# Patch embedding with six pixel places instead of eight, the other two moved by DMA into spare rows

**Profiler page.** The page is one execution under the profiler, slowest core; times in us unless marked ns, Lnnn a source line. Parts: engine busy times, 40 slices in busy tenths (PEclk is TensorE's granted clock), DMA queues, the critical chain, the costliest instruction groups (busy, mean ns, idle before and its releaser), DMA issues.

```text
span 1343.3 us, 40527 instructions
## 1 busy us (share of the span) xinstructions
PE 1143.6 (85%) x13284; PEld 1066.0 (79%) x13284; DVE 937.3 (70%) x3132; ACT 765.8 (57%) x2272; POOL 783.8 (58%) x886
## 2 busy tenths in 40 slices
PE   2689999999999999999761114999999999999998
PEld 2688888888888888888651113999999999999998
DVE  3356666666666676666638887888778877887784
ACT  2466666666676766666422421555556555655564
POOL 3556656565666656566200004777777777777774
PEclk9789999999999999999855555999999999999999
DMA  8657566666656666663000002555555555555554
GB/s 174 140 137 168 143 162 156 150 159 147 165 140 166 147 157 152 155 158 98 26 19 0 0 0 74 169 167 166 168 171 168 164 167 171 169 166 167 171 169 114
DMA packets 159224, 183.44 MB, mean 137 GB/s; under 512 B 28522, under 2 KB 140660, under 8 KB 159188
## 3 DMA queue, kind: packets, MB, share of 16 engines
q1 hardware_dynamic: 134612, 107.46, 33.4%
q0 software_dynamic: 24576, 75.52, 19.3%
HBM read 158.93 MB, written 14.35 MB: 129 GB/s over the span
## 4 chain that ended last, share of the span: by engine, by line
PE 36%; issue 20%; POOL 16%; DVE 14%; DMA 8%; SPq 3%; ACT 1%; DVEq 1%; POOLq 0%; ACTq 0%
POOL arena L542 15%; DMA arena<-ffn_table,index 7%; PE ps L1244 4%; PE ps L1256 4%; PE ps L1245 3%; PE ps L1187 3%; PE ps L1189 3%; PE ps L1188 3%; PE ps L1207 3%; DVE arena L974 2%; PE ps L1210 2%; PE ps L1208 2%; PE ps L1209 2%; DVE yT_b L830 2%; PE ps L1212 2%
## 5 line engine op out<-in xcount | busy, mean ns | idle before, releaser
L542 POOL DMA_INDIRECT arena<-ffn_table,index x384 | 389.9, 1015 | 249.4 <-DVE index L1107 142.1
L1187 PE MATMUL ps<-wtok_h,work 128*98 128x192 f16 x1024 | 258.9, 253 | 28.2 <-POOL work L495 18.7
L1189 PE MATMUL ps<-wtok_h,work 128*98 128x192 f16 x1024 | 256.2, 250 | 0.0
L1188 PE MATMUL ps<-wtok_l,work 128*98 128x192 f16 x1024 | 256.2, 250 | 0.0
L495 POOL TENSOR_TENSOR work<-arena,work 128x1568 f16<-128x1568 f32 x64 | 203.5, 3180 | 35.7 <-ACT work L577 35.7
L726 ACT ACTIVATE work<-ps 128x392 f16<-128x392 f32 x192 | 95.4, 497 | 198.8 <-PE ps L1213 126.1
L1408 PE MATMUL ps<-arena,work 128*98 128x192 f16 x768 | 189.9, 247 | 2.2 <-DVE work L1129 1.3
L1410 PE MATMUL ps<-arena,work 128*98 128x192 f16 x768 | 189.0, 246 | 0.0
L1409 PE MATMUL ps<-arena,work 128*98 128x192 f16 x768 | 189.0, 246 | 0.0
L718 ACT ACTIVATE work<-ps 128x768 f16<-128x768 f16 x192 | 148.6, 809 | 13.2 <-PE ps L1381 9.0
L1187 PEld LDWEIGHTS ps<-wtok_h,work 128*98 128x98 f16 x1024 | 130.4, 127 | 29.6 <-issue 18.7
(11 more groups left out here) (222 smaller groups left out, 3578.6 us busy)
## 6 DMA issues: line engine op xcount, KB each, us to landing
arena<-in_x_dram SPq DMA_DIRECT2D x384, 196.0 KB, 3.7
resid<-fresh SPq DMA_DIRECT2D x64, 147.0 KB
out_dram<-fresh SPq DMA_DIRECT2D x64, 147.0 KB
arena<-ffn_table,index POOLq DMA_INDIRECT x384
ffn_table<-tab_rows SPq DMA_DIRECT2D x32, 144.0 KB, 3.6
wm_in<-in_L_ffn_w_mfc_dram SPq DMA_DIRECT2D x32, 72.0 KB, 3.0
wf_a<-in_L_ffn_w_proj_dram SPq DMA_DIRECT2D x32, 48.0 KB, 2.7
wf_b<-in_L_ffn_w_proj_dram SPq DMA_DIRECT2D x32, 24.0 KB, 2.5
```

Source lines behind the costliest of these rows:

```text
L542: pool.indirect_dma_start(gathered[g][:, s, :], None, table, bass.IndirectOffsetOnAxis(index[g % 2][:, s:s + 1], 0)).then_inc(rows_in[g], 16)
L1187: nc.tensor.matmul(o, x_h[0:KX, p, j // 2, half, j % 2], wtok_h[0:KX, j, :], start=(j == 0), stop=False)
L1188: nc.tensor.matmul(o, x_h[0:KX, p, j // 2, half, j % 2], wtok_l[0:KX, j, :], start=False, stop=False)
L1189: last = nc.tensor.matmul(o, x_l[0:KX, p, j // 2, half, j % 2], wtok_h[0:KX, j, :], start=False, stop=(j == JH - 1))
```

**Starting point.**

- median of 3 runs: 1345.3 us (1343.45 to 1345.41)
- the profiled execution: its own time, its span: 1345.11 us, 1343.3 us
- 300 to 500 us (first stage): TensorE, VectorE, ScalarE, GpSimd busy: 189.94, 133.68, 136.73, 124.75 us of 200
- the same stretch: granted TensorE clock, DMA share: 1.00, 0.63
- 640 to 760 us (end of the first stage, selection): TensorE busy: 56.33 of 120 us, clock 0.62
- 806 to 1343 us (third stage): TensorE, GpSimd busy: 508.94, 389.89 of 537 us

**Task.**

```python
# B=64 images, N=196 tokens, E=192 channels, 12 heads of 16
p = x.reshape(B, 3, 14, 16, 14, 16).transpose(0, 2, 4, 1, 3, 5).reshape(B, 196, 768)
h = layernorm(p @ w_tok + b_tok, gamma, beta)
u = layernorm(h)
q, k, v = split(u @ w_qkv)                  # q and k divided by their norms over the tokens
attn = q * k / (196 + q * k.sum(tokens))    # channel by channel
h = h + (v * k * attn) @ w_attn + b_attn
u = layernorm(h)
mask = topk_mask(softmax(relu(u.mean(tokens) @ w1.T) @ w2.T), 768)   # 768 of 3072 features per image
out = h + relu((u @ w_mfc.T) * mask) @ w_ffn.T
```

**Patch.** The spare rows 3 and 7 of each group of eight (32 of 128) take the last two pixels of each run of eight: three SBUF-to-SBUF DMAs per image, one per colour channel, copy both of the high and low planes there after `low_x`. The embedding then runs over six pixel places. The bias has a matmul of its own with a row of ones (its weight tile is filled at the start with the high and the low part of the bias). The weights are loaded accordingly, in 14 DMAs instead of 7. The second norm's statistics are collected one step later, and all that follows it is one step later, with another order on VectorE.

```diff
@@ -52,7 +52,8 @@
     KX = P
     STEP = P // PATCH
     ODD = STEP // 2
-    BIAS = C_IN
+    SPARE = C_IN
+    JM = 2 * C_IN
     JH = PATCH // 2
     SLOTS = K // P
     FH = F // 2
@@ -107,8 +108,12 @@
             if 6 * E <= NG * B else None
 
         w2T = [t[0:R, :, :].rearrange("p g b -> p (g b)").bitcast(F32) for t in (lo_T, hi_T)]
-        wtok_h = sb("wtok_h", [P, JH, E], F16)
-        wtok_l = sb("wtok_l", [P, JH, E], F16)
+        wtok_h = sb("wtok_h", [P, JM, E], F16)
+        wtok_l = sb("wtok_l", [P, JM, E], F16)
+        btok_in = sb("btok_in", [64, E])
+        btok = sb("btok", [P, E], F16)
+        btok_high = sb("btok_high", [64, E], F16)
+        bias_rows = sb("bias_rows", [P, HALF], F16)
         wq_ah = sb("wq_ah", [P, 3 * E], F16)
         wq_al = sb("wq_al", [P, 3 * E], F16)
         wq_bh = sb("wq_bh", [P, 3 * E], F16)
@@ -117,6 +122,7 @@
         work = sb("work", [P, 4 * N * JH], F16)
         x_h, x_l = (work[:, k * 2 * N * JH:(k + 1) * 2 * N * JH].rearrange("p (u a t k) -> p u a t k", u=2, t=N, k=2)
                     for k in range(2))
+        planes = work[:, :].rearrange("p (k u a f) -> p k u a f", k=2, u=2, a=JH // 2)
         wp_a = sb("wp_a", [P, E])
         wp_b = sb("wp_b", [EB + 1, E])
         gam = sb("gam", [P, 2, E])
...
@@ -364,11 +370,17 @@
             gamma_row = gamma.rearrange("(a e) -> a e", a=1)
             beta_row = beta.rearrange("(a e) -> a e", a=1)
             loads = [
-                (wtok_in[h * ODD + c::STEP, :, :], tok_rows[c * PATCH:(c + 1) * PATCH, h * JH:(h + 1) * JH, :])
+                (wtok_in[h * ODD + c::STEP, 0:JM, :], tok_rows[c * PATCH:(c + 1) * PATCH, h * JH:h * JH + JM, :])
+                for c in range(C_IN) for h in range(2)
+            ]
+
+            loads += [
+                (wtok_in[h * ODD + SPARE::STEP, 2 * c:2 * c + 2, :],
+                 tok_rows[c * PATCH:(c + 1) * PATCH, h * JH + JM:(h + 1) * JH, :])
                 for c in range(C_IN) for h in range(2)
             ]
             loads += [
-                (wtok_in[BIAS:BIAS + 1, 0, :], b_tok.rearrange("(a e) -> a e", a=1)),
+                (btok_in[r:r + 1, :], b_tok.rearrange("(a e) -> a e", a=1)) for r in (0, 32)
             ]
             loads += [(t[0:HALF, h, :], r.to_broadcast([HALF, E]))
                       for t, r in ((gam, gamma_row), (bet, beta_row)) for h in range(2)]
@@ -397,6 +409,12 @@
                         dst = tile[first + c::STEP, :, :].rearrange("k (g t) j -> k g (t j)", g=G)
                         sp.dma_start(dst, src).then_inc(x_in[p], 16)
 
+            def move_planes(n, p):
+
+                sp.wait_ge(x_l_ready, n + 1)
+                for c in range(C_IN):
+                    sp.dma_start(planes[SPARE::ODD, :, p, c, :], planes[c::ODD, :, p, C_IN, :]).then_inc(x_moved[p], 16)
+
             sp.wait_ge(pads_set, 1)
             load_x(0, 0)
             sp.wait_ge(pads_set, 2)
@@ -426,8 +444,10 @@
                 sp.dma_start(image(m), fresh[0:HALF, p, :, :]).then_inc(fresh_copied[p], 16)
 
             def step1(n, p, i, on):
-                if on(9):
-                    copy_fresh(n - 9, 1 - p)
+                if on(10):
+                    copy_fresh(n - 10, p)
+                if on(2):
+                    move_planes(n - 2, p)
                 if on(0) and not (isinstance(n, int) and n < 2):
                     load_x(n, p)
                 if p == 1 and on(3):
...
@@ -519,11 +539,11 @@
                     affine(n - 3)
                 if on(0):
                     low_x(n, p)
-                if on(5):
-                    sum_products(n - 5)
-                    denominators(n - 5)
-
-            over_images(pool, 2, 5, step1, after={1: affine_weights})
+                if on(6):
+                    sum_products(n - 6)
+                    denominators(n - 6)
+
+            over_images(pool, 2, 6, step1, after={1: affine_weights})
 
 
             pool.memset(row[4], 1.0).then_inc(ones_set, 1)
@@ -651,25 +671,28 @@
                 last.then_inc(w2T_ready, 1)
 
             act.wait_ge(wtok_landed, 16 * N_WTOK)
-            nc.scalar.activation(wtok_h[0:KX, :, :], wtok_in[0:KX, :, :], ACT.Copy,
+            nc.scalar.activation(wtok_h[:, :, :], wtok_in[:, 0:JM, :], ACT.Copy, scale=S_TOK)
+            act.wait_ge(fills_set, 1)
+            nc.scalar.activation(btok[0:1, :], btok_in[0:1, :], ACT.Copy, scale=S_TOK)
+            nc.scalar.activation(btok_high[32:33, :], btok_in[32:33, :], ACT.Copy,
                                  scale=S_TOK).then_inc(wtok_h_ready, 1)
 
 
             def step1(n, p, i, on):
                 if on(0):
                     high_x(n, p)
-                if on(4):
-                    copy_hnT(n - 4)
                 if on(5):
-                    attention_sums(n - 5, 1 - p)
+                    copy_hnT(n - 5)
+                if on(6):
+                    attention_sums(n - 6, p)
                 if p == 1 and on(3):
                     high_tab(i - 1)
-                if on(2) or on(7):
+                if on(2) or on(8):
                     sqrt_of_var(n - 1)
-                if on(5):
-                    attention_roots(n - 5)
-                if on(3):
-                    normalise_h1(n - 3, n - 1)
+                if on(6):
+                    attention_roots(n - 6)
+                if on(4):
+                    normalise_h1(n - 4, n - 1)
 
             over_images(act, 2, LAG1 + 1, step1, after={1: high_wq, 2: copy_w2T})
 
...
@@ -860,8 +884,10 @@
             dve.wait_ge(fills_set, 1)
 
             dve.wait_ge(wtok_h_ready, 1)
-            nc.vector.scalar_tensor_tensor(out=wtok_l[0:KX, :, :], in0=wtok_in[0:KX, :, :], scalar=S_TOK,
-                                           in1=wtok_h[0:KX, :, :], op0=ALU.mult,
+            nc.vector.scalar_tensor_tensor(out=wtok_l[:, :, :], in0=wtok_in[:, 0:JM, :], scalar=S_TOK,
+                                           in1=wtok_h[:, :, :], op0=ALU.mult, op1=ALU.subtract)
+            nc.vector.scalar_tensor_tensor(out=btok[32:33, :], in0=btok_in[32:33, :], scalar=S_TOK,
+                                           in1=btok_high[32:33, :], op0=ALU.mult,
                                            op1=ALU.subtract).then_inc(wtok_ready, 1)
             dve.wait_ge(wq_h_ready, 1)
             nc.vector.scalar_tensor_tensor(out=wq_al[:, :], in0=wq_in_a, scalar=S_QKV, in1=wq_ah[:, :],
@@ -899,36 +925,36 @@
             def collected(c):
 
                 if not isinstance(c, int):
-                    return 6 * c - 12
-                return 2 * (min(c, B) + min(max(c - 1, 0), B) + min(max(c - 5, 0), B))
+                    return 6 * c - 16
+                return 2 * (min(c, B) + min(max(c - 2, 0), B) + min(max(c - 6, 0), B))
 
             def step1(n, p, i, on):
                 if on(6):
-                    add_attention(n - 6, p)
-                if on(2):
-                    collect(1, n - 2, stream(n - 2), h1_ready)
+                    attention_result(n - 6, p)
+                if on(7):
+                    add_attention(n - 7, 1 - p)
+                if on(7):
+                    collect(2, n - 7, summed(1 - p), resid_ready)
+                if on(3):
+                    collect(1, n - 3, stream(n - 3), h1_ready)
                 if on(1):
                     collect(0, n - 1, embedded(1 - p), embed_done)
-                if on(6):
-                    collect(2, n - 6, summed(p), resid_ready)
-                if on(1) or on(6):
-                    aggregate(n, [k for k, lag in ((1, 2), (0, 1), (2, 6)) if on(lag)], collected(n))
-                if on(7):
-                    keep_pooled(n - 7)
+                if on(1) or on(7):
+                    aggregate(n, [k for k, lag in ((2, 7), (1, 3), (0, 1)) if on(lag)], collected(n))
+                if on(8):
+                    keep_pooled(n - 8)
+                if on(5):
+                    attention_products(n - 5, 1 - p)
                 if on(4):
-                    attention_products(n - 4, p)
-                if on(3):
-                    low_hnT(n - 3)
-                if on(5):
-                    attention_result(n - 5, 1 - p)
+                    low_hnT(n - 4)
                 if p == 0 and on(2):
                     low_tab(i - 1)
-                if on(1) or on(6):
+                if on(1) or on(7):
                     invert(n)
                 if on(1):
                     normalise_embedded(n - 1, 1 - p, n)
-                if on(6):
-                    keep_ln(n - 6, n)
+                if on(7):
+                    keep_ln(n - 7, n)
 
             over_images(dve, 2, LAG1, step1)
 
@@ -1177,17 +1203,18 @@
 
             def embed(n, p, h):
                 if h == 0:
-                    pe.wait_ge(x_h_ready, n + 1)
-                    pe.wait_ge(x_l_ready, n + 1)
+                    moves = C_IN * 16
+                    pe.wait_ge(x_moved[p], moves * (n // 2 + 1) if isinstance(n, int) else (n - p) * (moves // 2) + moves)
 
```

(42 more changed lines are left out.)

**Predicted.** The prediction took TensorE to bound the first stage: 1.1 us less an image, 68 us over some 62 images, less 13 us for start and drain, gives 55 us saved and 1291 us, range 1268 to 1325 us.

**After the run.** Change in run time: +2.8%.

The changed kernel takes 1383.26 us (1378.49 to 1383.9, four runs) against 1344.78 us: a ratio of 1.0278, 95% interval 1.0258 to 1.0298. It is slower by 38 us where 54 us less were forecast. The profiled execution has a span of 1376.7 us against 1343.3 us.

The account below looks back on a forecast made before the run.

Parts of the forecast that it names:

- The matmuls: First stage, embedding on TensorE: 19 matmuls per half image instead of 24, 83 ns each, saving 0.83 us an image.
- the freed wait for VectorE's y: TensorE's stop before the projection, about 0.5 us an image: VectorE's new order should free most of it.
- The moves' way to the embedding: Three moves, issued in some 2 us, landing 2 to 3 us later, near 308 us; the embedding wants them at 309.5 us.
- SyncE's list: Time SyncE needs to issue its DMAs: said to grow toward 8 us a step, still under the 8.6 us step.
- the 1.1 us and 68 us of the forecast: Gain predicted in the first stage: 1.1 us an image, from between 0.83 and 1.33 us; 68 us over some 62 images.
- The way to the other side: Moves land behind image loads and SyncE's list, embedding waits about 1.3 us an image: about 1360 us; slower given 0.10.
- Start and drain: First stage's ends: seven more issues about 4 us, image 0's moves behind weight loads some 6 us, drain 3 us.

**Why the prediction was wrong.**

**The main cause.** The kernel became slower because the issue time of the three moves on SyncE (2.0 us for three, 2.2 us to the next issue) stands in its list ahead of the loads of the third stage's table, which TensorE transposes in every second step. These loads had landed only some 0.45 us before their use. With 2.2 us in front TensorE waits 2.6 us for them, and all that follows in the step is late by that: the pooled tokens, VectorE's norm and GpSimd's low half (the float16 rest of an image). SyncE itself waits for the low half before it starts the next list. This closes a ring of 20.6 us for two images, where TensorE's own work with its short waits for VectorE had taken 19.5. With only the table's transposes made one step later the changed kernel took 1299.9 us in place of 1383.3. With moves of the same shape that nothing needs, the kernel before took 1405.5 us in place of 1345.9, and with these moves and the later transposes 1338.9.

**The matmuls: right.** Ten fewer of 83 ns in an image were to save 0.83 us, and the freed wait for VectorE's y, the input of the projection, up to 0.5 us. The wait is gone from the list, and a step that nothing holds up fell from 9.54 to 7.95 us, 1.59 us and more than the 1.33 us that the two came to. Where the last 0.26 us come from stays open.

**The moves' way to the embedding: right by the trace, but not what mattered.** They were to land in time. In the changed kernel TensorE does not wait for them from 100 to 600 us; three go out in 2.0 us, as estimated, and each lands 1.9 us after its issue by the median, where 2 to 3 us were estimated.

**SyncE's list: this step failed.** The prediction held the time to issue SyncE's DMAs against the step, some 8 us against 8.6, and called it under. That treats the list as a rate, so much issue time per step. It did not ask what stands behind the moves in the list and who waits for it; the wait for the table's loads, 2.6 us in every second image, was in none of its terms. Where the list does bind as a rate, with the table's transposes one step later, it takes 9.09 us an image and not 8: for two images the issues alone come to 15.7 us, 7.8 an image, and the gaps between one group of issues and the next, which had no term, to 2.5 us (18.18 in all). So even then an image gains 0.66 us (9.75 less 9.09), some 41 us over 62 images, and not the 1.1 us and 68 us of the forecast. Against the kernel before with the same edit the changed one is 33 us faster (1299.9 against 1332.7).

**The way to the other side: the right sign, another mechanism.** It was to be the moves landing late behind the image loads and SyncE's list, with the embedding waiting, some 1360 us. The moves that nothing needs refute that as the cause: the embedding did not wait for them, and the time rose by 60 us. Only with the table's transposes one step later does the embedding wait for the moves, 1.5 us in every second image, because SyncE comes to them late; that run is the fastest of all.

**Start and drain: mis-sized, and even.** 13 us were set against the gain, 10 at the start and 3 at the drain. GpSimd's 11th low half came 7.5 us later, and from the last one to the third stage it took 7.7 us less. The start holds waits for the table too: with the table's transposes one step later in both kernels, the 11th low half is 5.5 us later (109.74 against 104.27 us).

**The clock: beside the cause.** TensorE's granted clock fell to a mean of 0.91 from 100 to 500 us, but it fell behind the wait for the table and was 1.00 in the step without it; with the transposes later it is 1.00 throughout these 400 us. In most table steps TensorE's part of the ring still runs at full speed (the pooling products take 0.93 us); in 5 of 24 the fall reaches into it (1.2 to 1.5 us). What the fall alone costs was not tried.

**What to carry to other kernels.**

Before putting DMAs into an engine's list, follow the list to its end: the price of an issue is paid by what stands behind it, and that can be a transfer for another stage with little slack. A list that is under the step as a sum can still close a ring if its first entry waits for work that hangs on its last one. And one step of slack for a single-buffered load, by using it a step later, can be worth more than the work saved: here 83 us, against the 33 us that the change brings once the step is there. Whether starting the moves from another engine, or behind the table's loads, would have opened the ring too was not tried.

**What the runs showed of the hardware.**

Issuing is not small here. Three SBUF-to-SBUF moves of 49 KB each take SyncE 2.0 us, six image loads of 196 KB each 4.1 us, a load of 24 KB alone 0.54 us, while each move lands 1.9 us after its issue. The Trainium skill, DMA: Bandwidth & Descriptors, section Issuing engines are not separate DMA queues, says that starting DMAs from several engines saves only the sequencer's time, which is usually small beside the DMA itself. This case differs: an issue of a move takes 0.61 us by the median, a third of the time to its landing, and with the table's transposes one step later SyncE's list, 9.09 us an image with its gaps, became the bound.

VectorE's first product for y went from 0.42 us to a median of 1.06 us in the new order, in which it meets GpSimd's product:

```profile
297.16 1.00 POOL L505 TENSOR_TENSOR z<-z,gam 98x384 f32<-98x384 f32 x1 [5.78 <-DVE z L824]
...
297.35 1.02 DVE L852 SCALAR_TENSOR_TENSOR yT_a<-vq,coef,k 128x196 f32<-128x196 f32 x1
```

It ends at 298.37 us, 0.2 us after GpSimd's. One step later it starts 0.02 us after GpSimd's, takes 1.20 us and ends 0.2 us after it again, so its end follows GpSimd's end and not its own start. The Trainium skill, SBUF — State Buffer, section SBUF: two separate sides, says that the two engines share a pair of ports under an exclusive lock, and that the loser waits for the whole instruction; these lines agree with it. This product comes behind z on VectorE and lies outside the ring. GpSimd's sum lies inside it: it starts 0.05 us after VectorE's second product for y and takes 1.23 us in place of 1.00. That this meeting is the reason was not tried.
